# Summing weighted neighbour rows over their slots: a strided VectorE reduce in place of identity matmuls that accumulate in PSUM

**Profile.** The page is one execution under the profiler, slowest core; times in us unless marked ns, Lnnn a source line. Parts: engine busy times, 40 slices in busy tenths (PEclk is TensorE's granted clock), DMA queues, the critical chain, the costliest instruction groups (busy, mean ns, idle before and its releaser), DMA issues.

```text
span 3575.4 us, 22139 instructions
## 1 busy us (share of the span) xinstructions
PE 1690.3 (47%) x3987; PEld 908.0 (25%) x3995; DVE 2418.3 (68%) x5777; ACT 1137.7 (32%) x2302; POOL 2514.3 (70%) x2640
## 2 busy tenths in 40 slices
PE   0044445534454445545465455554365445554443
PEld 0033333312232222322232222332132222321111
DVE  8767668766696657966588666976585555655554
ACT  3123334423353323533244333432132211322223
POOL 2575676777777767777677767777677777777752
PEclk9966667766676666766667766776677666776675
DMA  6555766655566555675467555564444443443321
GB/s 235 209 171 191 253 239 209 234 180 172 179 215 224 181 164 189 228 233 184 150 213 263 187 177 180 174 203 137 139 129 122 116 115 108 121 116 108 101 85 35
DMA packets 220547, 614.04 MB, mean 172 GB/s; under 512 B 66801, under 2 KB 110834, under 8 KB 193778
## 3 DMA queue, kind: packets, MB, share of 16 engines
q0 software_dynamic: 124416, 346.88, 31.8%
q1 hardware_dynamic: 95986, 265.69, 20.7%
HBM read 559.43 MB, written 52.95 MB: 171 GB/s over the span
## 4 chain that ended last, share of the span: by engine, by line
POOL 53%; issue 19%; DVE 13%; PE 9%; DVEq 2%; ACT 2%; DMA 2%; SPq 0%; ACTq 0%; POOLq 0%
POOL ring L551 47%; PE att_p L822 6%; POOL sorted_d L529 3%; DVE ring L1225 2%; POOL out_dram L566 2%; DVE cand L960 2%; DVE agg L1068 2%; DVEq L921 2%; PE lin_p L788 2%; POOL table_d L559 1%; DVE marked L956 1%; DVE agg L1061 1%; ACT L671 1%; PE lin_p L786 1%; DMA ring<-table_d,idx_loc 0%
## 5 line engine op out<-in xcount | busy, mean ns | idle before, releaser
L551 POOL DMA_INDIRECT ring<-table_d,idx_loc x1128 | 1080.5, 958 | 390.4 <-issue 345.8
L822 PE MATMUL att_p<-ring,ident 128*128 128x512 f32 (+2 forms) x1248 | 825.3, 827 | 1060.2 <-DVE ring L1225 1060.2
L551 POOL DMA_INDIRECT ring<-sorted_d,idx_cur x705 | 674.9, 957 | 214.9 <-issue 213.7
L822 PEld LDWEIGHTS att_p<-ring,ident 128*128 128x128 f32 (+1 forms) x1248 | 328.5, 276 | 1528.6 <-DVE ring L1225 1129.1
L1068 DVE TENSOR_REDUCE agg<-ring 128x256 f32<-128x2560 f32 (+9 forms) x120 | 452.5, 3771 | 220.0 <-DMA ring<-sorted_d,idx_cur 163.8
L551 POOL DMA_INDIRECT ring<-in_x_dram,idx_cur x423 | 404.7, 957 | 145.4 <-issue 128.0
L660 ACT ACTIVATE att_s<-att_p 128x256 f32<-128x256 f32 x128 | 49.2, 384 | 1115.7 <-PE att_p L822 1115.7
L788 PE MATMUL lin_p<-w_s,h_t 128*128 128x256 f32 x1024 | 402.9, 562 | 0.0
L960 DVE MAX8 cand<-marked 128x8 f32<-128x256 bf16 x1024 | 345.8, 409 | 2.0
L1225 DVE TENSOR_TENSOR ring<-ring,wh_p 128x2048 f32<-128x2048 f32 (+10 forms) x128 | 320.6, 2505 | 9.5
L788 PEld LDWEIGHTS lin_p<-w_s,h_t 128*128 128x128 f32 x1024 | 275.5, 282 | 117.8 <-issue 65.1
(11 more groups left out here) (153 smaller groups left out, 2748.6 us busy)
## 6 DMA issues: line engine op xcount, KB each, us to landing
adj_i<-in_adj_dram SPq DMA_DIRECT2D x208, 1024.0 KB, 5.6
ring<-table_d,idx_loc POOLq DMA_INDIRECT x1128, 2.8
pay<-in_x_dram SPq DMA_DIRECT2D x8, 2048.0 KB, 9.6
xs<-sorted_d SPq DMA_DIRECT2D x128, 128.0 KB, 7.3
ring<-sorted_d,idx_cur POOLq DMA_INDIRECT x705, 2.8
table_d<-tab SPq DMA_DIRECT2D x80, 132.0 KB, 2.0
ring<-in_x_dram,idx_cur POOLq DMA_INDIRECT x423, 3.3
sorted_d<-pay,rank_i POOLq DMA_INDIRECT x128
```

What stands on the lines that cost most here:

```text
L551: pool.indirect_dma_start(out=to[:, k * width:(k + 1) * width], out_offset=None, in_=source, in_offset=bass.IndirectOffsetOnAxis(ap=idx_at ...
L822: last = pe.matmul(att_p[:, 0:n * C], ident[0:on, :], r3[0:on, s:s + n, 0:C], start=(s == 0), stop=(s + 2 >= k))
```

**Starting point.**

| | before |
|---|---|
| time, median of 3 runs | 3574.4 us (3573.0 to 3580.07) |
| profiled execution, its own time / its span | 3577.08 us / 3575.4 us |
| PE busy, instructions | 1690.3 us (47%), 3987 |
| DVE busy, instructions | 2418.3 us (68%), 5777 |
| ACT busy, instructions | 1137.7 us (32%), 2302 |
| POOL busy, instructions | 2514.3 us (70%), 2640 |
| chain that ended last, by engine | POOL 53%, issue 19%, DVE 13%, PE 9% |
| slot-summing matmuls (L822) | 1248, 825.3 us busy, 827 ns each |
| ScalarE's copy of the sum (L660) | 128, 49.2 us busy |
| gathers of the second layer (L551) | 1128, 1080.5 us busy, 958 ns each |

**Task.**

```python
Wh = (x @ W).reshape(Bx, Nx, H, HEAD_DIM)
s1 = jnp.einsum('bnhd,d->bnh', Wh, a1)
s2 = jnp.einsum('bnhd,d->bnh', Wh, a2)
e = s1[:, :, None, :] + s2[:, None, :, :] + edge_emb[edge_types]
e = jnp.where(e > 0, e, 0.2 * e)
e = jnp.where((adj == 0)[..., None], jnp.float32(-1000000000.0), e)
alpha = jax.nn.softmax(e, axis=2)
h = jnp.einsum('bijh,bjhd->bihd', alpha, Wh).reshape(Bx, Nx, OUT_F)
# then a layer norm with gamma and beta, elu, the residual and a layer norm
```

**Change tried.** VectorE sums the weighted rows itself, right behind the multiplication, with a reduce over the slots that writes the tile of the sum (`att_s`) in SBUF. The widest tile takes a reduce over 16 slots for all partitions, one over the last 8 slots for the first 32 partitions, and an addition. TensorE's matmuls, ScalarE's copy, VectorE's addition of the second half and the semaphores `weighted` and `att_copied` go; `att_ready`, which frees the ring, is now raised by VectorE.

```diff
@@ scalar engine
-            def copy_att(j):
-                act.wait_ge(att_ready, j + 1)
-                act.activation(att_s[j % 2][:, :], att_p[:, 0:C], ACT.Copy).then_inc(att_copied, 1)
@@
-                if first(j - 1):
-                    copy_att(j - 1)
@@ tensor engine
-            def attend(j):
-                u = tile1(j)[1]
-                k = SLOTS[u]
-                pe.wait_ge(weighted, j + 1)
-                rows = ring_tile(1, j)
-                r3 = rows.rearrange("p (k c) -> p k c", c=ROW)
-                for s in range(0, k, 2):
-                    n = min(2, k - s)
-                    on = P if u or s < FULL else TOPS
-                    last = pe.matmul(att_p[:, 0:n * C], ident[0:on, :], r3[0:on, s:s + n, 0:C],
-                                     start=(s == 0), stop=(s + 2 >= k))
-                last.then_inc(att_ready, 1)
@@
-                if first(j):
-                    attend(j)
@@ vector engine, steps(r)
                 if first(j1):
-                    dve.wait_ge(att_copied, j1 + 1)
-                    v.tensor_tensor(att_s[j1 % 2][:, :], att_s[j1 % 2][:, :], att_p[:, C:2 * C], ALU.add)
                     b1, u1 = tile1(j1)
                     if u1 == T - 1:
                         q = b1 % 3
-                        settle()
@@ vector engine, end of steps(r)
                     v.tensor_tensor(g4[:, 0:w], g4[:, 0:w], p3[:, 0:w, :].unsqueeze(3)
-                                    .broadcast_to([P, w, H, DH]), ALU.mult).then_inc(weighted, 1)
+                                    .broadcast_to([P, w, H, DH]), ALU.mult)
+                    settle()
+                    to = att_s[j % 2]
+                    last = v.tensor_reduce(to[:, :], g3[:, 0:w, 0:C].rearrange("p k c -> p c k"), AX, ALU.add)
+                    if u == 0:
+                        v.tensor_reduce(rprod[0:TOPS, 0:C], g3[0:TOPS, FULL:, 0:C].rearrange("p k c -> p c k"),
+                                        AX, ALU.add)
+                        settle()
+                        last = v.tensor_tensor(to[0:TOPS, :], to[0:TOPS, :], rprod[0:TOPS, 0:C], ALU.add)
+                    last.then_inc(att_ready, 1)
```

More of the change, by code:

```diff
@@ L293, in build @@
         exp_ready = sem("exp_ready")
-        weighted = sem("weighted")
         att_ready = sem("att_ready")
-        att_copied = sem("att_copied")
         z2_ready = sem("z2_ready")
```

**Effect.** Change in run time: +2.2%.

The kernel after takes 3654.05 us (median of 8 runs, 3651.18 to 3656.21), the kernel before 3575.69 us beside it: ratio 1.0216, 95% interval 1.0204 to 1.0227. It is slower by 78 us. The forecast direction holds and the time lies inside the range, but the forecast rise was 25 us, a third of the measured one.

What follows compares the result with a forecast made beforehand. It took GpSimd's issue of gathers to bound the kernel where the change acts. 3574 us plus 12 us of lost issue plus 13 us in the last part gave about 3599 us, range 3568 to 3665 us.

Steps and rivals of the forecast that it cites:

- GpSimd's issue bounds the kernel before: Between 480 and 3190 us GpSimd's gathers were held up almost only by their own issue, 565.6 us, and 30.6 us by matmuls.
- A slot costs 0.45 us, the reduces 537 us, VectorE grows by 390 us: On VectorE, 1192 slots at the first layer's 0.45 us make 537 us; about 145 us removed leaves about 390 us growth.
- the idle time that the prediction meant to fill with the reduce: VectorE's at least 461 us idle on gathered rows between 480 and 3190 us, to take most of the 390 us.
- In the narrow rounds GpSimd loses 2 us a cycle, 12 us in all: Eleven narrow rounds of sixteen outgrow VectorE's little waiting there; lost GpSimd issue taken as 2 us over six cycles, 12 us.
- some 30 us behind in a cycle: VectorE's lag per cycle: narrow rounds growing by 3.2 us less about 1 us, with 10.8 us of the 24-slot tile.
- TensorE's and ScalarE's savings are off the path: Removing TensorE's 1248 accumulating matmuls and ScalarE's copy saves nothing on the path that ends last.
- The last part gains 13 us: In the last 385 us 23 tiles add 97 us, less 74.1 us of waiting and 10 us of additions: +13 us slower.
- The strongest way to the other side: TensorE and ScalarE chain longer than the reduce where VectorE sets the pace, GpSimd's 30.6 us go: about 3555 us; faster 0.13.

**Why the prediction was wrong in size, though right in direction.**

**The main cause.** VectorE now does 564 us of reduces inside a program that GpSimd has to wait for once it is about a round ahead. In the seven narrow rounds that follow the wide ones in each cycle VectorE's own length now sets the pace: GpSimd's stops for VectorE's results and for ring space grow from 133 to 219 us while its gathers stay the same, and that +86 us accounts for the +78 us of the time. With half of each reduce left out, and all else as in the changed kernel, the kernel took 3516 us against 3654 us and the stops fell to 79 us.

**"GpSimd's issue bounds the kernel before": right in the main.** 72% of the chain that ended last was GpSimd and issue, and over the kernel before, the changed one and the four variants the span less GpSimd's stops varies by some 10 us, once 27 us of stops that one trace puts down to issue are counted. But 133 us of stops were there before the change too.

**"A slot costs 0.45 us, the reduces 537 us, VectorE grows by 390 us": the first near, the last too small.** The reduces measured 564 us: a sum is a little slower than the maximum it was priced by (4.72 against 4.50 us for ten slots), and the form for 32 partitions costs as much as if it were for all (3788 against 3814 ns for 8 slots). The bigger gap is the wait for the linear layer, which rose from 139.1 us to 279.5 us. VectorE's program, span less waits for rows, grew by 550 us. TensorE's lower clock is worth some 40 to 50 us of that rise, by two runs: with as many matmuls run idly beside the reduces the wait was 238.7 us, 41 less, and with the sum over two slots only, no reduce and the low clock it was 188.6 us, 50 more than before. The rest is most easily read as a wait that had been hidden: VectorE used to stand waiting for gathered rows for 636 us, while TensorE's chain went on; with 161 us of such waits left, the chain shows. No run isolated this. If it is so, the idle time that the prediction meant to fill with the reduce was partly covering the chain.

**"In the narrow rounds GpSimd loses 2 us a cycle, 12 us in all": this is the step that failed.** From round 21 to round 112 the kernel lost 96.5 us (2320.7 to 2417.2 us), 17 us a cycle of 16 rounds. The prediction gave no working for its 2 us. The mean cycle of the middle of the run grew by 14.4 us: the seven narrow rounds that follow the wide ones by 18.7 us, the five wide rounds by 3.6 us, while the last four narrow rounds got shorter by 7.9 us. Narrow rounds now take 21.9 to 24.9 us, the last of a cycle 28.8 us. One narrow round in both traces, with 9 slots in the first layer and 5 in the second, from one maximum to the next; before:

```profile
1799.99 4.12 DVE L1068 TENSOR_REDUCE agg<-ring 128x256 f32<-128x2304 f32 x1
...
1813.03 0.42 DVE L1186 SCALAR_TENSOR_TENSOR z<-lin_p,xs 128x256 f32<-128x256 f32 x1 [1.05 <-PE lin_p L788]
...
1818.52 1.49 DVE L1225 TENSOR_TENSOR ring<-ring,wh_p 128x1280 f32<-128x1280 f32 x1
1819.93 4.06 DVE L1068 TENSOR_REDUCE agg<-ring 128x256 f32<-128x2304 f32 x1
```

After:

```profile
1849.42 4.05 DVE L1045 TENSOR_REDUCE agg<-ring 128x256 f32<-128x2304 f32 x1
...
1858.04 1.00 POOL L564 DMA_INDIRECT out_dram<-res,own_out  x1 [2.00 <-DVE res L901]
...
1862.32 0.42 DVE L1160 SCALAR_TENSOR_TENSOR z<-lin_p,xs 128x256 f32<-128x256 f32 x1 [1.50 <-PE lin_p L780]
...
1867.20 1.49 DVE L1199 TENSOR_TENSOR ring<-ring,wh_p 128x1280 f32<-128x1280 f32 x1 [0.44 <-issue]
1868.76 2.42 DVE L1203 TENSOR_REDUCE att_s<-ring 128x256 f32<-128x1280 f32 x1
1871.10 4.01 DVE L1045 TENSOR_REDUCE agg<-ring 128x256 f32<-128x2304 f32 x1
```

The round went from 19.94 to 21.68 us, and in it GpSimd stands still for 2.00 us before its store. Before, GpSimd had no such stop in any round from 32 to 111; after, it had 17.9 us of them a cycle. The prediction saw that GpSimd can lead by little more than a round, and then put in a small number instead of adding up rounds. It also took the eleven narrow rounds as one kind. Before the change VectorE's waits for rows, 88 us a cycle, lay in the wide rounds (51 us) and in the last four narrow ones (38 us), and in the seven between them there was none to fill. (Its "some 30 us behind in a cycle" is 35 us by its own terms, eleven times 2.2 us and 10.8 us.) Moving the store one round later, so that GpSimd may lead by more, gave back 22 us of the 78 and turned the rest of the wait into one for ring space (44.6 to 100.4 us): the short lead adds to the loss, and the length of VectorE's rounds makes it, as the seven narrow rounds stayed at 160.0 us a cycle with the store moved (159.7 without).

**"TensorE's and ScalarE's savings are off the path": wrong.** With TensorE summing two slots only and no reduce in its place, the kernel took 3488 us, 86 us less than before. The matmuls held the ring (GpSimd's wait for it fell from 30.9 to 7.9 us) and delayed VectorE and with it the stores (86.6 to 37.6 us); in the last part of the run, where the first layer's work is over, VectorE had waited for the sum's path over TensorE and ScalarE 20 times, 74.1 us in all, and this part alone went from 389 to 337 us. So the change is the sum of two effects of opposite sign: the path over TensorE gone, about -86 us, and the reduce on VectorE, about +166 us (3488 to 3654 us). That split is approximate, as the kernel of 3488 us keeps one matmul, the copy and VectorE's addition.

**"The last part gains 13 us": wrong in sign.** It went from 389 to 355 us. The prediction set 97 us of reduces against the 74.1 us of waits for the copy and the 10 us of additions. It left out that VectorE also waited 44 us for rows there, which the reduces could fill, and 35.5 us for ScalarE's elu, which stood behind the copy in ScalarE's program and is 14.8 us after.

**The strongest way to the other side** was that the chain had been longer than the reduce, for a time near 3555 us. The chain was indeed costly, about 86 us by the run with two slots summed and no reduce, but the reduce cost about twice as much.

**The granted clock doesn't cost the time by itself; how much it adds to the reduce's price is open.** It fell from 0.699 to 0.589, a mean between the levels of 1.2 and 2.4 GHz, when TensorE's busy time fell from 1690 to 1055 us. At the same low clock the kernel with two slots summed on TensorE and no reduce took 3488 us (0.595), and the one with half of each reduce 3516 us (0.594), both below the kernel before. With the same number of matmuls run idly beside the reduces the mean clock was 0.696 again, the wait for the linear layer fell by 41 us only, and the time stayed at 3649 us (ratio 1.0213 against 1.0216). But in that run the linear layer's matmuls themselves took 620 ns, against 646 in the changed kernel and 562 before, so no run shows the full reduces beside a linear layer as fast as before. The Trainium skill, "TensorE: Matmul & The Clock Gate", section "What's actually happening", says that the throttled state is the default and activity releases it; by that rule the clock should follow the matmuls, and the runs agree (0.589 without them, 0.696 with them).

**What to carry to other kernels.**

Where two engines take turns in setting the pace, idle time of the second one is worth only what lies in the stretches in which the new work will run; make a sum for each kind of round, not for the whole run. Then ask how far the pace-setter may run ahead, by every semaphore it waits for: here the store of the round before and the ring. The waits of the engine whose work doesn't change are a good single number: here they moved by 86 us when the time moved by 78 us. They say where the time went; only leaving part of the new work out said why.

The price of added work needn't be linear: beside the kernel with only two slots summed on TensorE (3488 us, still with one matmul, ScalarE's copy and VectorE's addition), half of the reduces cost about 28 us and the other half 138 us. A half step that looks nearly free says little of the whole one.

**What the hardware showed beyond this.**

A reduce whose neighbouring inputs lie apart in SBUF took longer for each element than one of the same shape and step read from PSUM. Two forms of one kernel, both from 192 elements to 8 with a step of 8 elements; `e` is in SBUF, `wh_p` in PSUM; kernel after:

```profile
L1130 DVE TENSOR_REDUCE mx<-e 128x8 f32<-128x192 f32 x8 | 3.9, 488 | 0.2
L1188 DVE TENSOR_REDUCE su<-wh_p 128x8 f32<-128x192 f32 x8 | 2.8, 349 | 0.0
...
L1130 DVE TENSOR_REDUCE mx<-e 128x8 f32<-128x32 f32 x8 | 1.6, 198 | 0.1
...
L1188 DVE TENSOR_REDUCE su<-wh_p 128x8 f32<-128x32 f32 x8 | 1.4, 181 | 0.0
```

From 32 to 192 elements the one in SBUF grows by 290 ns, 1.81 ns an element, the one in PSUM by 168 ns, 1.05 ns an element. (One takes a maximum, the other a sum. Among the big forms, both in SBUF, the sum is the slower, so the kind of operation is an unlikely reason, but no run took the same operation from both places.) The reduce that this change adds grows by 5577 ns from 1024 to 4096 elements, 1.82 ns an element. The first layer's maximum, whose neighbouring inputs lie 1024 bytes apart, grows by 1.67 ns an element in the kernel after:

```profile
L1045 DVE TENSOR_REDUCE agg<-ring 128x256 f32<-128x3328 f32 x8 | 45.8, 5728 | 0.2 <-DMA ring<-sorted_d,idx_cur 0.2
...
L1045 DVE TENSOR_REDUCE agg<-ring 128x256 f32<-128x1024 f32 x8 | 15.0, 1874 | 0.0
```

The Trainium skill, "SBUF — State Buffer", section "Door 1: The DMA port swizzle", says that SBUF is read in lines of 16 bytes and that each access that crosses to a new line pays a penalty; by that rule a step of 32 bytes or of a whole row should both pay it on every element. The slopes of 1.81 and 1.82 ns agree with it; the 1.67 ns of the maximum shows that something besides it counts. No run here read the same rows with a step of one element, so how much of the reduces' 564 us is due to the step stays open.
